# Second attention's numerators by halves of the tokens, output products woven in between

### What is the reference?

```python
def _L1_attn_ref(x, wq, bq, wk, bk, wv, bv, wo, bo):
    B, N, D = x.shape                       # 16, 256, 128; H = 16 heads of Dh = 8
    q = _fm((x @ wq + bq).reshape(B, N, H, Dh))
    k = _fm((x @ wk + bk).reshape(B, N, H, Dh))
    v = (x @ wv + bv).reshape(B, N, H, Dh)
    kv = jnp.einsum('bnhd,bnhe->bhde', k, v)
    z = 1.0 / (jnp.einsum('bnhd,bhd->bnh', q, k.sum(axis=1)) + 1e-06)
    scores = jnp.einsum('bnhd,bhde,bnh->bnhe', q, kv, z)
    return scores.reshape(B, N, D) @ wo + bo
...
x = x + ga * _L1_attn_ref(h, ...)
h = _layernorm(x, axis=-1) * (1 + cb) + sb
x = x + gb * _L1_ffn_ref(h, ...)
```

### What does the change do?

A chunk of numerators now holds one half of the positions (c // 4) of four batches, where it held all positions of two. So the first four chunks fill the first half of `R1`, which the first four chunks of output products read. The waits follow: a chunk of numerators waits for the `KVM` of its four batches, and output products c for four or eight copies. TensorE's output products 0, 1 and 2 stand behind numerators 5, 6 and 7 and the turns of 4, 5 and 6; VectorE's gates 0 and 1 stand behind quotients 6 and 7. The gate product goes to `EX`, a buffer of the keys' features that is free by then, as `CT` is still in use.

```diff
             def linear_residual(c):
                 gp.wait_ge(l_mul, c + 1)
-                gp.tensor_tensor(R2[:, 4 * c:4 * c + 4, :], CT[c % 2][:, :].rearrange("p (n d) -> p n d", n=4),
+                gp.tensor_tensor(R2[:, 4 * c:4 * c + 4, :], EX[c % 2][:, :].rearrange("p (n d) -> p n d", n=4),
                                  R2[:, 4 * c:4 * c + 4, :], ALU.add).then_inc(l_od, 1)
...
             for c in range(8):
                 act.wait_ge(l_tr, c + 1)
-                A(R1_bi[:, 2 * c:2 * c + 2, :], banks[6 + c % 2].rearrange("p (b i) -> p b i", b=2), ACT.Copy).then_inc(l_ev, 1)
+                A(R1_bi[:, 4 * (c % 4):4 * (c % 4) + 4, 128 * (c // 4):128 * (c // 4) + 128],
+                  banks[6 + c % 2].rearrange("p (b i) -> p b i", b=4), ACT.Copy).then_inc(l_ev, 1)
...
-            pe.wait_ge(l_kvd, 32)
-            for c in range(8):
-                pe.wait_ge(l_kkd, 2 * (2 * c + 2))
+            def numerators(c):
+                pe.wait_ge(l_kkd, 2 * (4 * (c % 4) + 4))
                 if c >= 2:
                     pe.wait_ge(l_ndd, c - 1)
                 for j in range(4):
-                    b, jt = 2 * c + j // 2, j % 2
-                    last = mm(banks[2 * (c % 2) + j // 2][:, ND * jt:ND * jt + ND],
+                    b, jt = 4 * (c % 4) + j, c // 4
+                    last = mm(banks[2 * (c % 2) + j // 2][:, ND * (j % 2):ND * (j % 2) + ND],
                               q_bi[:, b, 128 * jt:128 * jt + 128], KVM[:, b, :], start=True, stop=True)
                 last.then_inc(l_nd, 1)
-                if c:
-                    turn_attention(c - 1)
-            turn_attention(7)
-            pe.wait_ge(l_ev, 8)
-            for c in range(8):
+            def output_products(c):
+                pe.wait_ge(l_ev, 4 * (c // 4) + 4)
                 if c >= 2:
                     pe.wait_ge(l_mul, c - 1)
...
+            pe.wait_ge(l_kvd, 32)
+            for c in range(8):
+                numerators(c)
+                if c:
+                    turn_attention(c - 1)
+                if c >= 5:
+                    output_products(c - 5)
+            turn_attention(7)
+            for c in range(3, 8):
+                output_products(c)
...
-            for c in range(8):
+            def quotients(c):
                 ve.wait_ge(l_nd, c + 1)
...
             def linear_gate(c):
                 ve.wait_ge(l_o, c + 1)
-                gate_projection(c, banks[4 + c % 2], MOD[1][:, 2, :], CT[c % 2][:, :], l_mul, l_od)
+                gate_projection(c, banks[4 + c % 2], MOD[1][:, 2, :], EX[c % 2][:, :], l_mul, l_od)
...
-            for c in range(4):
+            for c in range(8):
+                quotients(c)
+                if c >= 6:
+                    linear_gate(c - 6)
+            for c in range(2, 4):
                 linear_gate(c)
             for _ in feed_statistics(0):
                 pass
```

### What does the profiler show before the change?

How to read it: one execution, slowest core, us unless ns; L and a number is a source line. 1 busy time by engine, 2 the same in 40 slices (tenths; PEclk the granted TensorE clock), 3 DMA queues, 4 the chain that set the end, 5 groups by cost and what they waited for, 6 DMA issues and landing times.

```text
span 1074.9 us, 21825 instructions
## 1 busy us (share of the span) xinstructions
PE 853.6 (79%) x8587; PEld 648.4 (60%) x8587; DVE 722.4 (67%) x1573; ACT 460.1 (43%) x773; POOL 397.3 (37%) x446
## 2 busy tenths in 40 slices
PE   2483679999999999987558998999999687147774
PEld 1243468888888888875435655565666376025553
DVE  6672435565555655533577898978788587989994
ACT  3860023333333333334455555666556544322331
POOL 6463001333334334325433334434343206323544
PEclk7696689999999999988669999999999799579997
DMA  5057211333333323363100000000000000000111
GB/s 139 1 157 216 42 38 42 76 76 65 66 92 74 71 65 74 87 154 70 25 1 1 2 1 2 1 2 2 1 1 1 1 1 1 0 0 4 21 26 30
DMA packets 69743, 46.45 MB, mean 43 GB/s; under 512 B 35184, under 2 KB 60984, under 8 KB 68920
## 3 DMA queue, kind: packets, MB, share of 16 engines
q1 hardware_dynamic: 52776, 24.72, 10.0%
q0 software_dynamic: 8032, 19.11, 7.0%
q10 hardware_dynamic: 8832, 1.22, 0.7%
HBM read 30.05 MB, written 12.06 MB: 39 GB/s over the span
## 4 chain that ended last, share of the span: by engine, by line
PE 43%; DVE 26%; DMA 8%; SPq 6%; ACT 6%; issue 5%; POOL 5%; ACTq 0%; POOLq 0%; DVEq 0%
PE PS L1058 7%; PE PS L1173 5%; PE PS L1175 5%; PE PS L1174 5%; PE PS L1078 4%; PE PS L1038 4%; PE PS L1062 4%; PE PS L1039 3%; SPq L349 2%; DMA REG<-inverse_sums 2%; DVE HB L1786 2%; DVE REG L1581 2%; DVE XX L1446 2%; DVE XX L1452 2%; DVE AM L1437 2%
## 5 line engine op out<-in xcount | busy, mean ns | idle before, releaser
L1562 DVE TENSOR_REDUCE MX<-PS 128x2 f32<-128x512 f32 x256 | 171.2, 685 | 172.6 <-PE PS L1039 171.3
L776 ACT ACTIVATE REG<-PS 128x1024 f32<-128x1024 f32 x128 | 131.6, 1028 | 241.4 <-PE PS L1062 238.6
L1058 PE MATMUL PS<-XX,TB 96*128 96x64 f16 x2048 | 160.3, 246 | 7.8 <-DMA XX<-NEG 4.5
L1038 PE MATMUL PS<-TM,YY 128*128 128x256 f16 x512 | 129.1, 284 | 33.7 <-DMA YY<-REG 16.6
L1058 PEld LDWEIGHTS PS<-XX,TB 96*128 96x128 f16 x2048 | 133.8, 120 | 23.5 <-issue 12.8
L613 POOL TENSOR_TENSOR HH<-HB,HH 128x512 f16<-128x512 f32 x64 | 75.6, 1182 | 172.3 <-ACT HH L833 172.3
L1039 PE MATMUL PS<-KM,YY 128*128 128x256 f16 x512 | 126.2, 278 | 0.0
L863 ACT ACTIVATE SG<-PS 128x512 f32<-128x512 f32 x128 | 76.2, 595 | 110.3 <-PE PS L1175 110.0
L1786 DVE SCALAR_TENSOR_TENSOR HB<-PS,SG 128x512 f32<-128x512 f32 x128 | 87.3, 682 | 44.4 <-ACT SG L863 44.4
L1062 PE MATMUL PS<-XX,KC 97*128 97x128 f16 x1024 | 107.8, 229 | 0.0
L1173 PE MATMUL PS<-XH,XX 128*128 128x512 f16 x256 | 98.1, 383 | 10.0 <-DVE HB L1786 9.7
(11 more groups left out here) (235 smaller groups left out, 1659.5 us busy)
## 6 DMA issues: line engine op xcount, KB each, us to landing
REG<-inverse_sums POOLq DMA_DIRECT2D x60, 128.0 KB, 2.9
YY<-queries_content ACTq DMA_DIRECT2D x224, 4.0 KB
KC<-keys_strips SPq DMA_DIRECT2D x16, 192.0 KB
keys_strips<-REG POOLq DMA_DIRECT2D x12, 224.0 KB, 7.8
R<-in_L_attn_x SPq DMA_DIRECT2D x32, 64.0 KB, 2.7
queries_position<-REG POOLq DMA_DIRECT2D x2, 960.0 KB, 13.9
queries_content<-REG POOLq DMA_DIRECT2D x2, 960.0 KB, 18.3
XX<-queries_position SPq DMA_DIRECT2D x60, 32.0 KB
```

The source lines that it names most:

```text
L776: A(P[jt][:, 1024 * up:1024 * up + 1024].rearrange("p (k x) -> p k x", k=2), ST[u % 2], ACT.Exp).then_inc(exp_done, 1)
L1038: mm(o, yp[:, a], TM[p][:, 31 - a:31 - a + T], start=True, stop=False)
L1058: mm(o_pos[:, a], TB[p][0:96, y0:y0 + 128], xp[0:96, 8 * bank + a], start=(a == 0), stop=False, skip_group_check=True)
L1562: nc.vector.tensor_reduce(MX[h % 2][:, 2 * kk:2 * kk + 2], banks[4 + kk % 2].rearrange("p (a j) -> p a j", a=2), AX_X, ALU.max)\
```

### What were the times without the change?

| | before |
|---|---|
| median of 3 runs | 1076.53 us (1075.4 to 1077.13) |
| the profiled execution | 1076.74 us, its span 1074.9 us |
| mean granted TensorE clock | 0.903 |
| PE busy | 853.6 us (79%) |
| DVE busy | 722.4 us (67%) |
| ACT busy | 460.1 us (43%) |
| POOL busy | 397.3 us (37%) |

### What was predicted before the run?

VectorE and TensorE were taken to bound the numerator stage, and VectorE, ScalarE and GpSimd work the path after it. Idle 3.0 plus overlap 1.4 less 1.2 gave 3.2 us: 1076.5 - 3.2 = 1073.3 us, range 1071.6 to 1075.4.

### What happened to the run time?

Run time stayed within half a per cent, down by 0.41%.

The changed kernel took 1072.45 us (median of 12 runs, 1070.96 to 1074.64) beside 1076.83 us for the kernel before (12 runs). The ratio is 0.9959, 95% interval 0.9948 to 0.997, so 4.4 us or 0.4% faster. A second set of 12 runs, made later for an experiment, gave 1073.25 us and 0.9966 (0.9953 to 0.9979).

What follows compares the result with a forecast made beforehand.

Steps and rivals of the forecast that it cites:

- The stage is saturated by two engines: Numerator stage: each of eight chunks takes 1.63 us on VectorE and 1.64 us on TensorE, so added work delays later quotients.
- An output product costs TensorE 0.5 us: Numerator stage on TensorE: about 0.5 us put in front of each of numerators 6 and 7.
- Statistics 3.2 us earlier: First statistics, at 904.91 before: 3.0 us idle gone, 1.4 of gate and addition overlapped, less 1.2 added.
- third term: End of the numerator stage: quotient 7 ends at 899.0, 1.2 us later than before.
- Gate 1 and 2 follow at once, gate 3 waits for an addition: VectorE after quotient 7: gate 1 ends at 899.7, gate 2 near 900.4, gate 3 behind addition 1 at 901.7.
- The shift arrives nearly whole: From the statistics to the end: order unchanged, so the 3.2 us reaches the end nearly whole, 1076.5 to 1073.3 us.
- The later meetings of VectorE and GpSimd: After the statistics: how both engines meet, as at the shift additions, may change the time by a microsecond either way.

### Why was the prediction right, and where a term was off?

Forecast were 1073.3 us and a chance of 0.78 for faster by over 0.2%; measured were 1072.45 us (ratio 0.9959, 0.9948 to 0.997), and in a second set 1073.25.

The main cause of the gain: the first four output products, their gates and additions no longer wait for the second half of the attention. VectorE's idle 3.02 us ahead of its first gate is gone, and the first gate and its addition stand among the last quotients. From the end of the last quotient to the first statistics it took 2.66 us instead of 7.07. First quotient to first statistics fell from 20.05 us to 17.22, in both profiles of the change (in the second profile of the kernel before, where TensorE's clock fell inside the stage, it was 20.92), and that stage is a serial part of the path to the end. With the new order by halves alone and nothing overlapped, the stage took 20.05 us and the kernel 1076.09 us beside 1076.37.

Point by point:

- *The stage is saturated by two engines, and what is put into it makes the last quotients late.* Right. VectorE waited 0.99 us for numerators 6 and 0.18 us for numerators 7 (chunks are counted from 0).
- *An output product costs TensorE 0.5 us.* This term was mis-sized. Four of them were one row of 32 matmul records and 3.99 us in the trace before (the row below), so one is 1.0 us. In the changed kernel a woven one put 0.89 us between the turn and the next numerators. So TensorE, and not the gate of 0.7 us on VectorE, set the start of the eighth quotient: VectorE still waited 0.18 us for its numerators. It ended 1.58 us later, counted from the first quotient, where 1.2 had been forecast.

```profile
899.67 3.99 PE L1305 MATMUL PS<-YY,R 128*128 128x128 f32 x32 [1.11 <-ACT R L904]
```

- *Statistics 3.2 us earlier: 3.0 of idle time and 1.4 of gate and addition, less 1.2.* Measured 2.83. The first two terms came out at 4.41 together (7.07 less 2.66 us), the third at 1.58, so the difference is that third term. The gates had been read as 1.3 us apart before; their starts were 0.90, 1.31 and 1.23 us apart, which changed nothing in the sum. The two parts of the gain, the wait for the last copy and the weaving, were shown apart: with only the copy's wait taken away, the stage fell by 1.38 us and the kernel to 1075.17 us, beside 1076.37.
- *Gate 1 and 2 follow at once, gate 3 waits for an addition.* Right: gates 1 and 2 ran in one stretch of 1.28 us, gate 3 came after 0.86 us of waiting for GpSimd. This depends on gate 0 between the quotients: with the products woven on TensorE and all gates behind the quotients, product 2 waited 1.88 us for the bank of gate 0 and kept the last turn waiting, TensorE's granted clock was 0.50 in the three microseconds behind that wait, and the kernel took 1076.18 us, all gain lost. By estimate 1.4 us of that stage's 19.81 were the clock; at full clock it would have taken some 18.4 us, and about half of the gain would have stayed.
- *The shift arrives nearly whole.* Right for the shift. With four extra VectorE products ahead of the statistics, 3.86 us of delay moved the first five hidden products of the feed-forward layer by 3.85 to 3.87 us. The later meetings of VectorE and GpSimd, named as what might change the time by a microsecond, did not: the two shift additions took 3.47 us in both.
- *What was not foreseen:* the gain at the end was 4.4 and 3.8 us by the medians, more than the stage's 2.83. By the 95% intervals of the ratios the first gain is 3.2 to 5.6 us, which leaves 2.83 out, and the second 2.3 to 5.1, which holds it. The forecast had no term for TensorE's clock in the tail. Behind one wait of 2.8 us, eight matmuls took 2.60 us in both profiles of the changed kernel and 3.98 to 4.30 us in all six profiles of kernels whose stage was longer, 0.7 to 0.95 us net. Together with 2.83 that makes 3.5 to 3.8 us. The stage's shift was 0.4 us smaller than forecast, and a gain that had not been counted more than made this good. That the second median, 1073.25 us, lies on the forecast of 1073.3 is luck; the first lies 0.85 us below it. What decides whether the wait is followed by the fall was not tested, so this second part is observed, not explained.

### What carries over to other kernels?

Where one stage needs all chunks of the one before, look at what a chunk holds. Another cut, here half of the tokens of four batches in place of all tokens of two, can let the second stage begin at half time, at no extra work; by itself it brings nothing until the waits and the order on each engine use it. Weave on every engine of the loop at once: a product that waits in order for a bank, with its reader placed late on another engine, blocks all that stands behind it, and here the idle time was followed by a stretch at half clock as well. Take the cost of a piece of work from the length and count of its row, with the number of records that one piece makes (8 for four f32 products here), and not from a neighbouring one that looks alike (4 for four transposes).

### What did the runs show of the hardware?

- TensorE's clock can fall in the middle of a stage that ran at full clock in the other profile of the same kernel: 0.50 over 901 to 903 us, behind waits of 0.98 and 1.11 us, and the stage took 20.92 instead of 20.05 us. With the products woven on TensorE alone it was 0.50 over 902 to 905 us, behind a wait of 1.88 us.
- A fall cost less than the matmuls say. Behind the wait of 2.8 us eight took 1.4 to 1.7 us longer, the hidden product behind them came 1.0 to 1.3 us later, and the next one made up 0.3 to 0.4 (5.75 to 5.80 us apart instead of 6.11).
- A VectorE product of 128x512 with both inputs from SBUF took 1.07 and 1.75 us beside GpSimd's additions and 0.68 us without them.
